# A recommendation tower on one core: nine fields matched instead of eight, dense features inside layer 1's chunks, the step order changed

### What does this kernel compute?

```python
e = jnp.stack([tbl_f[ids[:, f]] for f in range(26)], axis=1)   # 512 samples, rows of 128 float32
sd = jnp.einsum('bfd,bd->bf', e, dense)                        # dense: (512, 128)
ss = jnp.einsum('bfd,bgd->bfg', e, e)
iu, ju = jnp.triu_indices(26, k=1)
z = jnp.concatenate([dense, sd, ss[:, iu, ju]], axis=1)        # 128 + 26 + 325
h = jnp.concatenate([z, dense], axis=1)                        # 607 columns
h = jnp.maximum(h @ W_top1 + b_top1, 0.0)                      # W_top1: (607, 512)
h = jnp.maximum(h @ W_top2 + b_top2, 0.0)                      # W_top2: (512, 256)
y = h @ W_top3                                                 # (512, 1)
```

### What does the change do?

A ninth field (10) is matched, so 17 are gathered (68 indirect DMAs). The dense features have no matmuls of their own: rows of `pairsT` that no product fills take them, loaded once by DMA from a copy the host lays out, and the weights of both of their uses lie in the same rows of `w1_sb` and of a second array `w1_more`, which VectorE adds. The transposed dense features, made by TensorE before, are loaded as such. `pairsT` holds all four tiles. The list of steps changes: all of tile 1's groups are transposed during matching, both halves of the Grams of tiles 0 and 1 come in a row, and later steps are interleaved in another order, in tiles 2 and 3 too; most of the filler matmuls of `keep_busy` are left out. The move out of a bank into `embT` walks over the samples first, then over the fields. In the last layer 1 the four outputs are split over two steps.

```diff
-MATCHED = [0, 4, 7, 8, 16, 18, 19, 22]
+MATCHED = [0, 4, 7, 8, 10, 16, 18, 19, 22]
...
-LAST_ROWS = SLOTS * (MERGED - 4 * (KC - 1))
-GROUP_STARTS = [[0, 4, 8, 12, 16, NG]] * (TILES - 1) + [[0, 4, 8, 12, 16, 17, NG]]
+SPARE_ROWS = SLOTS - NV
+DENSE_FIRST = SLOTS * (MERGED % 4)
+DENSE_PLACES = [(KC - 1, DENSE_FIRST, P - DENSE_FIRST)]
+DENSE_PLACES += [(k // 4, SLOTS * (k % 4) + NV, SPARE_ROWS) for k in range(MERGED)]
+GROUP_STARTS = [[0, 4, 8, 12, 15, NG]] * (TILES - 1) + [[0, 4, 8, 12, 15, 16, NG]]
...
-LAST_DVE_MOVES = [QUADRANTS[:6], QUADRANTS[:7]]
-LAST_ACT_MOVES = [QUADRANTS[6:8], QUADRANTS[7:11]]
-LAST_POOL_MOVES = [QUADRANTS[8:], QUADRANTS[11:]]
+LAST_DVE_MOVES = [QUADRANTS[:6], QUADRANTS[:6]]
+LAST_ACT_MOVES = [QUADRANTS[6:9], QUADRANTS[6:11]]
+LAST_POOL_MOVES = [QUADRANTS[9:], QUADRANTS[11:]]
...
+def dense_places():
+    out = [(chunk, row + i) for chunk, row, count in DENSE_PLACES for i in range(count)]
...
-        dense_sb = sb("dense_sb", [P, TILES, D])
-        pairsT = [sb(f"pairsT{i}", [P, KC, 4, NJ]) for i in range(2)]
+        pairsT = sb("pairsT", [P, TILES, KC, 4, NJ])
-        w1a = sb("w1a", [P, H1])
-        w1b = sb("w1b", [P, H1])
-        w1d = sb("w1d", [P, H1])
+        w1_more = sb("w1_more", [P, KC, H1])
...
-        early = [("fields", t, g) for t in range(2) for g in range(len(GROUPS[t]))][:8]
+        early = [("fields", t, g) for t in range(2) for g in range(len(GROUPS[t]))]
-            take = 0 if m == 0 else 2 if m == 5 else 1
-            steps += [("match", m, 0)] + ([("dense", 0, 0)] if m == 1 else []) + early[:take]
+            take = 2 if m == 2 else 1
+            steps += [("match", m, 0)] + ([("base", 0, 0)] if m == 1 else []) + early[:take]
-            ("gram", 0, 0), ("fields", 1, 3), ("fields", 1, 4), ("gram", 0, 1), ("layer1 dense", 0, 0),
-            ("layer1 dense", 0, 1), ("gram", 1, 0), ("fields", 2, 0), ("layer1", 0, 0), ("layer1", 0, 1),
-            ("gram", 1, 1), ("layer2", 0, 0), ("layer2", 0, 1), ("layer1 dense", 1, 0), ("layer1 dense", 1, 1),
-            ("layer1", 1, 0), ("layer1", 1, 1), ("fields", 2, 1), ("layer3", 0, 0), ("layer2", 1, 0),
-            ("layer2", 1, 1), ("fields", 2, 2), ("fields", 2, 3), ("layer3", 1, 0), ("fields", 2, 4),
-            ("layer1 dense", 2, 0), ("layer1 dense", 2, 1), ("gram", 2, 0), ("gram", 2, 1), ("fields", 3, 0),
-            ("fields", 3, 1), ("layer1", 2, 0), ("layer1", 2, 1), ("fields", 3, 2), ("layer2", 2, 0),
-            ("layer2", 2, 1), ("layer1 dense", 3, 0), ("layer1 dense", 3, 1), ("fields", 3, 3), ("layer3", 2, 0),
-            ("fields", 3, 4), ("fields", 3, 5), ("gram", 3, 0), ("gram", 3, 1), ("layer1", 3, 0), ("layer1", 3, 1), ("layer2", 3, 0),
-            ("layer2", 3, 1), ("layer3", 3, 0)]
-        BANK = ("dense", "fields", "layer2", "layer3")
+            ("gram", 0, 0), ("gram", 0, 1), ("gram", 1, 0), ("gram", 1, 1), ("fields", 2, 0), ("fields", 2, 1),
+            ("layer1", 0, 0), ("fields", 2, 2), ("layer1", 0, 1), ("fields", 2, 3), ("layer2", 0, 0), ("layer2", 0, 1),
+            ("fields", 2, 4), ("layer1", 1, 0), ("layer1", 1, 1), ("layer3", 0, 0), ("gram", 2, 0), ("gram", 2, 1),
+            ("layer2", 1, 0), ("layer2", 1, 1), ("layer1", 2, 0), ("layer1", 2, 1), ("fields", 3, 0), ("fields", 3, 1),
+            ("layer3", 1, 0), ("fields", 3, 2), ("fields", 3, 3), ("fields", 3, 4), ("fields", 3, 5),
+            ("gram", 3, 0), ("gram", 3, 1), ("layer2", 2, 0), ("layer2", 2, 1), ("layer1", 3, 0), ("layer3", 2, 0),
+            ("layer1", 3, 1), ("layer2", 3, 0), ("layer2", 3, 1), ("layer3", 3, 0)]
+        BANK = ("fields", "layer2", "layer3")
...
-            dst = embT[:, t * P:(t + 1) * P, G0 + group[0]:G0 + group[0] + len(group)].rearrange("p b f -> p f b")
-            return dst, bank[:, n, 0:len(group) * P].rearrange("p (f b) -> p f b", b=P)
+            dst = embT[:, t * P:(t + 1) * P, G0 + group[0]:G0 + group[0] + len(group)]
+            return dst, bank[:, n, 0:len(group) * P].rearrange("p (f b) -> p b f", b=P)
...
-            dst = pairsT[t % 2][SLOTS * x:SLOTS * (x + 1), 0:KX[x], s, cols]
-            return dst, folded[t % 2][SLOTS * s:SLOTS * (s + 1), x:x + 4 * KX[x] - 3:4, s % PAIR, cols]
+            dst = pairsT[SLOTS * x:SLOTS * x + NV, t, 0:KX[x], s, cols]
+            return dst, folded[t % 2][SLOTS * s:SLOTS * s + NV, x:x + 4 * KX[x] - 3:4, s % PAIR, cols]
...
                 full = TP // 16 * 16
                 sp.dma_start(raw[0:full, m % RAWS, :], table[0:full, :]).then_inc(raw_in[m % RAWS], 16)
                 sp.dma_start(raw[full:TP, m % RAWS, :], table[full:TP, :]).then_inc(raw_in[m % RAWS], 16)
+                if m == NM - 2:
+                    sp.dma_start(w1_sb[:, :, :], w1p.rearrange("p (k n) -> p k n", k=KC)).then_inc(w1_in, 16)
                 if m == 1:
-                    sp.dma_start(dense_sb[:, :, :], dense.rearrange("(t p) d -> p t d", p=P)).then_inc(dense_in, 16)
+                    sp.dma_start(denseT[:, :], dense_cols).then_inc(dense_in, 16)
                     with nc.allow_non_contiguous_dma(reason="a small mask laid on partitions"):
                         sp.dma_start(other[:, :], other_rows).then_inc(other_in, 16)
-            sp.wait_ge(hi_ready, NM - 1)
-            sp.dma_start(w1a[:, :], w1[0:D, :]).then_inc(w1_in, 16)
-            sp.dma_start(w1b[:, :], w1[D + F + F * (F - 1) // 2:, :]).then_inc(w1_in, 16)
-            sp.dma_start(w1_sb[:, :, :], w1p.rearrange("p (k n) -> p k n", k=KC)).then_inc(w_in, 16)
+                if m == 4:
+                    for x in range(4):
+                        first, last = SLOTS * x + NV, SLOTS * (x + 1)
+                        sp.dma_start(pairsT[first:last, :, 0:KX[x], :, :].rearrange("p t k s j -> p t (k s j)"),
+                                     dense_rows[first:last, :, 0:KX[x] * P]).then_inc(dense_placed, 16)
+                    sp.dma_start(pairsT[DENSE_FIRST:P, :, KC - 1, :, :].rearrange("p t s j -> p t (s j)"),
+                                 dense_rows[DENSE_FIRST:P, :, (KC - 1) * P:KC * P]).then_inc(dense_placed, 16)
+            sp.dma_start(w1_more[:, :, :], w1q.rearrange("p (k n) -> p k n", k=KC)).then_inc(w1_in, 16)
             sp.dma_start(w2_sb[:, :, :], w2.rearrange("(k p) n -> p k n", p=P)).then_inc(w_in, 16)
             with nc.allow_non_contiguous_dma(reason="small vectors laid on partitions"):
                 sp.dma_start(w3_sb[:, :], w3.rearrange("(k p) o -> p (k o)", p=P)).then_inc(w_in, 16)
...
-                if kind == "dense":
-                    src = bank[:, bank_no(step) % 2, :]
-                    wait_bank_full(act, step)
-                    nc.scalar.activation(denseT[:, :].rearrange("p (g v j) -> p g v j", j=NJ, v=PAIR), by_column(src),
-                                         ACT.Copy)
-                    move_bank(step, embT[:, :, 0], src)
+                if kind == "base":
+                    act.wait_ge(dense_in, 16)
+                    nc.scalar.activation(embT[:, :, 0], denseT[:, :], ACT.Copy).then_inc(base_moved, 1)
...
-                        nc.vector.tensor_tensor(w1d[:, :], w1a[:, :], w1b[:, :], ALU.add).then_inc(w1d_ready, 1)
+                        nc.vector.tensor_tensor(w1_sb[:, :, :], w1_sb[:, :, :], w1_more[:, :, :],
+                                                ALU.add).then_inc(w1_ready, 1)
...
-                        keep_busy(3)
+                        keep_busy(2)
-                            pe.wait_ge(spare_ready, 3)
+                            pe.wait_ge(base_moved, 1)
+                            pe.wait_ge(spare_ready, 1)
...
-                elif kind == "layer1 dense":
-
-                    if t == 0:
-                        pe.wait_ge(w1d_ready, 1)
-                        pe.wait_ge(match_moved, NM)
-                    else:
-
-                        pe.wait_ge(h1_moved[k], t)
-                    for o in (2 * k,) if t == TILES - 1 else (2 * k, 2 * k + 1):
-                        nc.tensor.matmul(acc[k][:, o % 2, :], w1d[:, o * P:(o + 1) * P],
-                                         denseT[:, t * P:(t + 1) * P],
-                                         start=(o % 2 == 0), stop=False)
-                        pe.wait_ge(fold_done, QUARTERS * t + 2)
-                        keep_busy(6)
-                        for o in (1, 3):
-                            nc.tensor.matmul(last_layer1_out(o), w1d[:, o * P:(o + 1) * P],
-                                             denseT[:, t * P:(t + 1) * P], start=True, stop=False)
-
+
+                        pe.wait_ge(h1_moved[0], t)
+                        pe.wait_ge(h1_moved[1], t)
-                        for o in LAST_LAYER1_ORDER:
...
-                        keep_busy(6)
-                    if t == 0:
-                        pe.wait_ge(w_in, 16 * 5)
-                        pe.wait_ge(spare_ready, 2)
+                    if t == 0 and k == 0:
+                        pe.wait_ge(dense_placed, 16 * 5)
+                        pe.wait_ge(w1_ready, 1)
```

(67 more changed lines are left out.)

### Where does the old version spend its time?

One profiled execution on the slowest core, in us unless ns is written; L12 is line 12 of the kernel. 1 busy time (PEld: TensorE's weight loads), 2 busy tenths in 40 slices (PEclk: granted clock), 3 DMA queues, 4 the chain that ended last, 5 costly groups with the idle time before them and its releaser, 6 DMA issues.

```text
span 115.7 us, 2489 instructions
## 1 busy us (share of the span) xinstructions
PE 97.7 (84%) x1008; PEld 83.7 (72%) x1008; DVE 67.2 (58%) x106; ACT 60.0 (52%) x107; POOL 73.6 (64%) x92
## 2 busy tenths in 40 slices
PE   4928949997989889796999997978899699797992
PEld 4917728785656657475999996966798698696980
DVE  5397499998989898970257049031037621459111
ACT  0527464799894959626568236235436333154120
POOL 2777777777786777777777777677677660027000
PEclk9999999999999999999999999999999999999999
DMA  2799999999955599511222122122112110000000
GB/s 49 222 264 271 246 263 261 254 240 246 243 127 166 138 356 321 117 45 47 54 69 50 45 68 51 45 54 60 51 51 68 45 45 23 0 6 0 6 0 1
DMA packets 7933, 13.50 MB, mean 117 GB/s; under 512 B 3337, under 2 KB 4361, under 8 KB 7794
## 3 DMA queue, kind: packets, MB, share of 16 engines
q1 hardware_dynamic: 5618, 8.62, 28.5%
q0 software_dynamic: 2304, 4.72, 16.0%
HBM read 13.34 MB, written 0.00 MB: 115 GB/s over the span
## 4 chain that ended last, share of the span: by engine, by line
PE 60%; DVE 20%; ACT 6%; issue 5%; DMA 5%; SPq 1%; DVEq 0%; ACTq 0%
PE acc L544 24%; PE wide L572 12%; PE acc L617 10%; DVE mask L412 6%; DMA raw<-tbl_in 5%; DVE pairsT L472 4%; DVE lo L422 4%; PE bank L552 3%; ACT embT L316 3%; PE bank L639 3%; DVE pairsT L466 2%; PE acc L585 2%; PE acc L601 2%; DVE folded L460 2%; PE bank L629 2%
## 5 line engine op out<-in xcount | busy, mean ns | idle before, releaser
L293 POOL DMA_INDIRECT rows<-tbl_in,idx x72 | 70.0, 972 | 23.2 <-issue 21.6
L412 DVE TENSOR_TENSOR mask<-idsb,wide 125x2048 fp32r<-125x2048 int32 (+1 forms) x16 | 31.9, 2016 | 4.8 <-PE acc L544 2.9
L544 PE MATMUL acc<-mask,hi 125*128 125x512 f32 x64 | 26.5, 436 | 5.7 <-DVE mask L412 3.2
L544 PE MATMUL acc<-mask,lo 125*128 125x512 f32 x64 | 25.1, 412 | 2.3 <-DVE lo L422 2.3
L316 ACT ACTIVATE embT<-bank 128x512 f32<-128x512 f32 (+2 forms) x19 | 18.2, 1007 | 8.7 <-PE bank L552 8.7
L544 PEld LDWEIGHTS acc<-mask,hi 125*128 125x128 f32 x64 | 13.0, 205 | 10.9 <-issue 4.8
L544 PEld LDWEIGHTS acc<-mask,lo 125*128 125x128 f32 x64 | 12.7, 199 | 6.1 <-DVE lo L422 3.5
L572 PE MATMUL wide<-embT 128*64 128x54 f32 x512 | 16.2, 223 | 0.9 <-ACT embT L360 0.9
L572 PEld LDWEIGHTS wide<-embT 128*64 128x64 f32 x512 | 15.4, 138 | 1.7 <-issue 1.3
L460 DVE COPY_PREDICATED folded<-other,wide 128x208 f32<-128x208 int32 x16 | 6.0, 389 | 15.3 <-ACT folded L371 15.3
L617 PE MATMUL acc<-pairsT,w_sb 128*128 128x128 f32 x96 | 11.4, 277 | 2.1 <-DVE pairsT L472 2.1
(11 more groups left out here) (47 smaller groups left out, 84.8 us busy)
## 6 DMA issues: line engine op xcount, KB each, us to landing
raw<-tbl_in SPq DMA_DIRECT2D x8, 448.0 KB
idsb<-ids_row_in SPq DMA_DIRECT2D x8, 256.0 KB, 8.5
rows<-tbl_in,idx POOLq DMA_INDIRECT x72, 6.1
w_sb<-w1p_in SPq DMA_DIRECT2D x1, 1024.0 KB
w_sb<-W_top_in SPq DMA_DIRECT2D x1, 512.0 KB
raw<-tbl_in SPq DMA_DIRECT2D x8, 52.0 KB
dense_sb<-r_dense_features_in SPq DMA_DIRECT2D x1, 256.0 KB, 7.9
w1a<-W_top_in SPq DMA_DIRECT2D x1, 256.0 KB, 2.6
```

Of the source, the lines that this page charges most:

```text
L293: pool.indirect_dma_start(out=rows[:, t, n, :], out_offset=None, in_=tables[f], in_offset=bass.IndirectOffsetOnAxis(ap=idx[:, t, f:f + 1], ...
L412: nc.vector.tensor_tensor(mask[:, part[0]:part[-1] + 1, :], idsb[0:TP, m, :][:, None, :].to_broadcast(shape), row_ps[:, part[0]:part[-1] + ...
L544: last = nc.tensor.matmul(dst, part[t % 2][:, r * D:(r + 1) * D], mask[:, r, :], start=(n == 0), stop=(n == len(order) - 1))
```

### How fast was the old version?

| | before |
|---|---|
| median of three runs | 116.86 us (116.49 to 118.12) |
| the profiled execution: its own time, its span | 117.5 us, 115.7 us |
| busy: PE, DVE, ACT, POOL | 97.7, 67.2, 60.0, 73.6 us |
| chain of waits by engine | PE 60%, DVE 20%, ACT 6%, issue 5%, DMA 5% |

### What did the forecast say?

TensorE's ordered work, matching first, and the gathers were taken as bounds, both putting the last Gram at 95.5 us; with a 15.3 us tail the span is 110.8, 4.9 less than before, so 112.0 us, range 109.5 to 115.5.

### Did it help?

Change in run time: +1.3%.

| | before | changed |
|---|---|---|
| median | 116.85 us (116.49 to 118.12, 4 runs) | 118.94 us (118.12 to 119.51, 4 runs) |
| profiled execution: its own time, its span | 117.5 us, 115.7 us | 118.88 us, 117.0 us |
| ratio to before | | 1.0131, interval 1.0073 to 1.0189 |
| busy: PE, DVE, ACT, POOL | 97.7, 67.2, 60.0, 73.6 us | 94.9, 72.2, 56.5, 71.3 us |

The account below looks back on a forecast made before the run.

Parts of the forecast that it names:

- A ninth field puts that at about 59.3: 5.5 us lost in front: Matching on TensorE: its last move, at 53.9 us before, would end at about 59.3, all 5.5 us on the path.
- The extra loads: Second weights, first weights and dense rows meet a saturated DMA; gathered rows come late, each match step stretches half a microsecond.
- The strongest way to the other side: In matching: extra loads make rows late for groups taken earlier, new holes equal the old; 118 us, chance of slower 0.10.
- some 32 us: TensorE's work between matching and the last Gram: Grams 12, layers 1 11.4, layers 2 3.8, transposes and layer 3 about 5.
- 4 of holes: TensorE idle between matching and the last Gram, in tile 2's layer 1 and the last fields' bank moves: 4 us.
- The gathers' bound: Before tile 3's Gram: with 68 gathers instead of 72 the last ends near 89.8 us, allowing that Gram at about 95.5.
- the 5.7 us that were carried over from before: Lag from the last gather's end to the last Gram's start, taken to stay at 5.7 us.
- The tail of 15.3 us stays: From the last Gram's start to the end of the span: 15.3 us as before, give or take half a microsecond.

### Why was the prediction wrong?

**The main cause.** TensorE stands still in the middle of matching, because the changed list of steps hands it gathered groups before their rows have landed. After each match TensorE transposes one or two groups of gathered fields; the changed list takes tile 0's groups one or two matches earlier than the one before. In the changed kernel it waits 5.4 us for rows right after the third match (3.7 in one piece), and then runs the fourth match at half the granted clock. With the groups dealt one match later (tile 0's fourth and fifth two) and nothing else touched, the waits go, and the kernel takes 113.05 us instead of 118.94, 0.964 of the kernel before. With only the early deal put into the kernel before, that one takes 123.89 us instead of 116.83 (ratio 1.049).

**The step that failed: "A ninth field puts that at about 59.3: 5.5 us lost in front".** The prediction carried over the period of a match (5.5 us) and took the new deal of gathered groups to be free. Matching ended 11.4 us later. 5.3 of that is the ninth match, measured in the kernel with the later deal; the other 6.1 us are the hole, about 4.5 of standing still and 1.6 of lowered clock. The data for it was in the trace of the kernel before: from a gather's issue to its landing it took 6.1 us by the median and 7.9 at most. With one gather each 1.25 us from 3.1 us on, the fifteenth is issued near 21 us and landed near 27 us by the median, 28.5 by the longest, while the third match is done near 25 us. That is an estimate of 2 to 3.5 us of waiting. The prediction used the gathers' time only for the last tile, where it hardly binds, and not for the first, where it does.

**The extra loads.** They were named as a danger, rightly, and they enlarge the hole without making it. With only the dense rows loaded later, the row that ends the wait landed in 7.6 us instead of 9.8, and the kernel took 116.0 us; a wait of 3.3 us was left. So they account for about half of the lost time: matching ended 3.6 of the 6.1 us earlier, 1.6 of that through the clock that stayed up, and the ratio fell from 1.013 to 0.992, where the later deal brought it to 0.964. The other two loads that the prediction feared, the first and the second weights, were issued at 40.3 and 45.0 us, behind the hole, and had no part in it. With the later deal alone, rows still took up to 10.1 us, and TensorE waited for none in matching. The wait is the difference between two times, the landing of a group's last row and TensorE's arrival at it, and neither shows in the duration of an instruction. The Trainium skill, DMA: Bandwidth & Descriptors, section Issuing engines are not separate DMA queues, says that DMAs initiated by the scalar, sync or gpsimd engine run on the same 16 DMA engines and interleave. The traces agree: SyncE's loads delayed GpSimd's gathered rows, which took up to 10.1 us to land with these engines' share at 1.0, and 2.5 us at the end of the kernel with the later deal, where little else moved.

**The strongest way to the other side.** It was the right one (rows late for the groups that matching takes earlier, 118 us), with too low a chance, and with the wrong form: not each step stretched by half a microsecond, but the step from the third match to the fourth by about six. That its 118 us came so close to the measured 118.94 is in part luck. One subtraction for the third match would have made it the likeliest case.

**Behind matching the sum held.** The forecast had 36.2 us from the end of matching to tile 3's Gram, "some 32 us" of work and 4 of holes. From tile 0's Gram to tile 3's the changed kernel took 35.5, with TensorE busy for 32.7; the one with the later deal 35.7, also with 32.7; the kernel before 46.3, with 41.9. So most of the 10.8 us given back is work that TensorE no longer does there, and only 1.5 us are smaller holes. By TensorE's busy times in that stretch the dense features' own matmuls were 3.9 us, tile 2's layer 2, which now runs behind tile 3's Gram while its products are folded, 2.2, filler matmuls 1.7, and the eight transposes of tile 1 moved forward into matching 1.2. None of these was timed alone.

**The gathers' bound.** The last gather was forecast to end at 89.8 us and ended at 91.4, since some took 1.4 us and one 2.3 instead of 0.94. In the changed kernel it did not matter, TensorE came too late for it. With the later deal TensorE comes to tile 3's last gathered row just as it has landed (94.3 us), and starts the last Gram at 95.2 us, where 95.5 was forecast. For TensorE's own work that is a sum that held. For the gathers it is luck: the last one ended at 92.7 us there, 2.9 later than forecast, and the last Gram started 2.4 us behind it, not the 5.7 us that were carried over from before.

**The tail.** "The tail of 15.3 us stays" was off by 0.6 us: it took 15.9. Between the two halves of the last layer 1, TensorE now does tile 2's layer 3, 0.53 us in the chain.

**What the clock did.** After about 4 us of near idleness the granted clock of the stretch from 31 to 37 us was 0.59, and 16 matmul pieces took 5.73 us (0.36 each), where with the dense rows late 14 at full clock took 3.20 (0.23 each). Half is the lower of its two levels (1.2 GHz instead of 2.4). The Trainium skill, TensorE: Matmul & The Clock Gate, Part 1, describes such a gate to half rate that goes by how busy the array has been. The trace agrees: the granted clock was 1.00 until 28 us, 0.69 over the wait's last 3 us, and 1.00 again from 37 us on. It is an addition of about 1.6 us, not the cause: with the dense rows late the clock stayed up behind a wait of 3.3 us, and the kernel still took 0.992 of the time before, against 0.964 with the later deal. Nor does it tell the four executions of the changed kernel apart: 118.88 and 118.99 us had a mean granted clock of 0.956 and 0.942, and 118.12 and 119.51 us one of 0.985 and 0.986.

### What carries over to other kernels?

A list of steps that an engine walks in order is a schedule of deadlines. For each step moved earlier, subtract two times: the landing of its last load (its issue plus the landing time that the trace shows at that load on the DMA engines), and the engine's arrival at the step. When new loads go into a stretch where the DMA engines are already full, take the landing times up as well. And look at the first tiles, not only at the last one: a stall in the middle of a phase that everything waits for is paid in full.

### What did the runs show of the hardware that was not expected?

**The order of a move's walk.** ScalarE's moves of four transposed fields from PSUM into `embT` became much shorter when they walk over samples first and fields second, so that four neighbouring floats are written in a row. Groups by line and shape, ScalarE: the kernel before, then the changed one (busy us, mean ns of one, then idle):

```profile
L316 ACT ACTIVATE embT<-bank 128x512 f32<-128x512 f32 x15 | 16.2, 1113 | 4.6 <-PE bank L552 4.6
L360 ACT ACTIVATE embT<-acc 128x512 f32<-128x512 f32 x8 | 8.8, 1096 | 2.9 <-PE acc L544 2.9
```

```profile
L368 ACT ACTIVATE embT<-acc 128x512 f32<-128x512 f32 x9 | 9.9, 1095 | 3.4 <-PE acc L544 3.4
L327 ACT ACTIVATE embT<-bank 128x512 f32<-128x512 f32 x10 | 6.4, 653 | 1.6 <-PE bank L552 1.6
```

1,113 ns fell to 653 for the same 512 elements a partition, while the moves of matched fields, which still write one float in every 32, stayed at 1,096 and 1,095. The prediction gave this nothing. The Trainium skill, SBUF — State Buffer, Door 1: The DMA port swizzle, says that SBUF has 16-byte lines, that consecutive accesses to the same line run at full bandwidth, and that each access that crosses to a new line pays a penalty. These rows agree: four floats in a row are 16 bytes, while in the kernel before each float was written 128 bytes from the one before it. VectorE's move of the same shape fell too, from 1,037 to 692 ns. No run changed the order of this walk alone, and the read from PSUM changed its order with it.

**How much a full DMA delays a gathered row.** The same kind of load of 64 KB (128 rows of 512 bytes) took 2.4 us at least and 10.1 us at most in one execution of the changed kernel, by what else was under way. The loads of the dense rows, 268 KB issued from 14.2 to 17.3 us, came with a throughput of 182 GB/s at a DMA share of 1.07 (23 to 28 us). With only these loads moved to later, the same stretch carried 252 GB/s at 1.06, and the kernel before 249 at 1.05: with them the engines are as busy and carry less. The stretch in the kernel with these loads later:

```profile
23.00:28.00 5.00, 2.79 (x15) 2.09 (x13) 4.95 (x3) 4.43 (x7) 3.78 (x5) 1.00 1.06 252
```

Whether it is the small pieces of these loads or the few partitions that they write to (5 to 64) was not tried.
